# Three two-bank slots for the first MLP product and two banks for the second

### Which function is being tuned?

```python
def reference(x, ...):                       # x: (4, 16, 512, 512) f32
    # layer 0
    x = x + depthwise_conv3x3(x) + pos_b
    xt = tokens(x)                           # (4, 512*512, 16)
    y = aff(xt, alpha1, beta1, color1)
    xt = xt + window_attention(y) @ proj_w.T + proj_b   # 8x8 windows, 2 heads of 8
    h1 = gelu(aff(xt, alpha2, beta2, color2) @ fc1_w.T + fc1_b)   # 16 -> 64 channels
    xt = xt + (h1 @ fc2_w.T + fc2_b)                              # 64 -> 16 channels
    x = from_tokens(xt)
    # layers 1 to 3, each:
    x = x + conv3x3(relu(conv3x3(x) + b1)) + b2
    return x
```

### What does the change do?

The eight banks are divided anew: three slots of two banks each hold halves of the first product, and two single banks hold second products. Row n's two halves take slots 2n and 2n+1 modulo 3. The four first products of a row are issued together, and they wait for the first GELU of the row before; the second product of row n-1 is issued behind the first product of row n and waits for VectorE's read of row n-3. ScalarE takes the halves in the order 0, 1. There are three output buffers in place of two, and the loops of all engines are unrolled over three sets in place of one or two. The diff, without the bodies of the stores, in which only the buffer's index is renamed:

```diff
--- before.py
+++ after.py
@@ -826,6 +826,7 @@
 MSETS = IMAGES * BPI // SB
 MUNITS = MSETS * R // MROWS
 MROW = MUNITS * MROWS
+MRING = 3
 STORES = 16 * 3 * SB
 
 
@@ -835,125 +836,116 @@
     with ExitStack() as ctx:
         sb = lambda name, shape, dt=F32: ctx.enter_context(nc.sbuf_tensor("mlp_" + name, shape, dt))
         sem = lambda name: ctx.enter_context(nc.semaphore("mlp_" + name))
-        wide = ctx.enter_context(nc.psum_tensor("mlp_ps", [P, MROWS, PAIRS, W], F32))
+        wide = [ctx.enter_context(nc.psum_tensor(f"mlp_ps{i}", [P, 2, W], F32)) for i in range(MRING)]
+        narrow = [ctx.enter_context(nc.psum_tensor(f"mlp_out{i}", [P, W], F32)) for i in range(2)]
         fc2 = sb("fc2", [P, 2 * C])
         zt = [sb(f"z{s}", [P, MROWS, W]) for s in range(4)]
         hid = [sb(f"hid{s}", [P, PAIRS, W]) for s in range(2)]
-        yt = [sb(f"y{s}", [P, QC, QR, 2, R // QR // 2, QW]) for s in range(2)]
+        yt = [sb(f"y{s}", [P, QC, QR, 2, R // QR // 2, QW]) for s in range(MRING)]
         fc2_in = sem("fc2_in")
         z_in = [sem(f"z_in{s}") for s in range(4)]
-        y_out = [sem(f"y_out{s}") for s in range(2)]
+        y_out = [sem(f"y_out{s}") for s in range(MRING)]
         fc1_done, hid_ready, fc2_done, y_ready = sem("fc1_done"), sem("hid_ready"), sem("fc2_done"), sem("y_ready")
         block = ctx.enter_context(nc.Block())
 
-        def run(body, eng, last):
-
-            for u in range(4):
-                body(u, u % 4, 0, 0)
-            with eng.Fori(1, MSETS) as m:
-                for u in range(4):
-                    body(m * 4 + u, u, m, m)
-            for u in range(MUNITS, last + 1):
-                body(u, u % 4, MSETS - 1, u // 4)
+        def run(body, eng, per_set, drain=0):
+
+            n = MRING * per_set
+            for t in range(n):
+                body(t, t, 0)
+            rounds = MSETS // MRING
+            if rounds > 1:
+                with eng.Fori(1, rounds) as k:
+                    for j in range(n):
+                        body(k * n + j, j, k)
+            for t in range(rounds * n, MSETS * per_set + drain):
+                body(t, t % n, t // n)
 
         @block.sync
         def _(sp):
             sp.dma_start(fc2[:, :], fc2_d).then_inc(fc2_in, 16)
 
-            def move(u, s, m, k):
-                if within(u, 0, MUNITS):
-                    if within(u, 4, MUNITS):
-                        sp.wait_ge(y_ready, MROWS * (u - 3))
-                    sp.dma_start(zt[s][:, :, :], z[bass.ds(m * SB, SB)].rearrange("b (c r) w -> (b c) r w", r=R)[
-                        :, s * MROWS:(s + 1) * MROWS, :]).then_inc(z_in[s], 16)
-            run(move, sp, MUNITS - 1)
+            def move(u, j, k):
+                if within(u, 4, MUNITS):
+                    sp.wait_ge(y_ready, MROWS * (u - 3))
+                sp.dma_start(zt[j % 4][:, :, :], z[bass.ds((k * MRING + j // 4) * SB, SB)].rearrange("b (c r) w -> (b c) r w", r=R)[
+                    :, j % 4 * MROWS:(j % 4 + 1) * MROWS, :]).then_inc(z_in[j % 4], 16)
+            run(move, sp, R // MROWS)
 
         @block.gpsimd
         def _(pool):
             by_parity = y.rearrange("(q c) e t x -> e c q t x", c=C)
 
-            def store(m, s):
+            def store(m, j, k):
                 first = IP // 2 * (m // (BPI // SB)) + 2 * SB * (m % (BPI // SB))
                 pool.wait_ge(y_ready, R * (m + 1))
...
-            with pool.Fori(0, MSETS // 2) as k:
-                for s in range(2):
-                    store(k * 2 + s, s)
-            for s in range(2):
-                pool.wait_ge(y_out[s], STORES * MSETS // 2)
+                                       ).then_inc(y_out[j], 16)
+            run(store, pool, 1)
+            for s in range(MRING):
+                pool.wait_ge(y_out[s], STORES * len(range(s, MSETS, MRING)))
 
         @block.tensor
         def _(pe):
             pe.wait_ge(fc2_in, 16)
 
-            def fc2_row(n, r):
+            def fc1_row(n, j, k):
+                s, r = j // MROWS % 4, j % MROWS
+                if r == 0:
+                    pe.wait_ge(z_in[s], 16 * (k * MRING + j // R + 1))
+                if within(n, 1, MROW):
+                    pe.wait_ge(hid_ready, 2 * n - 1)
+                for p in range(PAIRS):
+                    rows = slice(p * 2 * C, (p + 1) * 2 * C)
+                    last = nc.tensor.matmul(wide[(2 * j + p // 2) % MRING][:, p % 2, :], w1[rows, p, :], zt[s][rows, r, :],
+                                            start=True, stop=True)
+                last.then_inc(fc1_done, 1)
+
+            def fc2_row(n, j):
                 pe.wait_ge(hid_ready, 2 * (n + 1))
+                if within(n, 2, MROW):
+                    pe.wait_ge(y_ready, n - 1)
                 for p in range(PAIRS):
-                    last = nc.tensor.matmul(wide[p * 2 * C:(p + 1) * 2 * C, r, 0, :], fc2[:, :], hid[r][:, p, :],
+                    last = nc.tensor.matmul(narrow[j % 2][p * 2 * C:(p + 1) * 2 * C, :], fc2[:, :], hid[j % 2][:, p, :],
                                             start=True, stop=True)
                 last.then_inc(fc2_done, 1)
 
-            def fc1_row(n, s, r, pairs):
-                for p in pairs:
-                    rows = slice(p * 2 * C, (p + 1) * 2 * C)
-                    last = nc.tensor.matmul(wide[:, r, p, :], w1[rows, p, :], zt[s][rows, r, :], start=True, stop=True)
-                last.then_inc(fc1_done, 1)
-
-            def unit(u, s, m, k):
-                for r in range(MROWS):
-                    n = u * MROWS + r
-                    if within(u, 1, MUNITS + 1):
-                        fc2_row(n - MROWS, r)
-                    if within(u, 0, MUNITS):
-                        if r == 0:
-                            pe.wait_ge(z_in[s], 16 * (k + 1))
-                        fc1_row(n, s, r, (2, 3, 1))
-                        if within(u, 1, MUNITS):
-                            pe.wait_ge(y_ready, n - MROWS + 1)
-                        fc1_row(n, s, r, (0,))
-            run(unit, pe, MUNITS)
+            def row(n, j, k):
+                if within(n, 0, MROW):
+                    fc1_row(n, j, k)
+                if within(n, 1, MROW + 1):
+                    fc2_row(n - 1, j - 1)
+            run(row, pe, R, 1)
 
         @block.scalar
         def _(act):
-            def unit(u, s, m, k):
-                if not within(u, 0, MUNITS):
-                    return
-                for r in range(MROWS):
-                    n = u * MROWS + r
-                    if within(u, 1, MUNITS):
-                        act.wait_ge(fc2_done, n - MROWS + 1)
-                    for half in (1, 0):
-                        act.wait_ge(fc1_done, 2 * n + (1 if half else 2))
-                        nc.scalar.activation(hid[r][:, 2 * half:2 * half + 2, :], wide[:, r, 2 * half:2 * half + 2, :], ACT.Gelu,
-                                             bias=b1[:, 0:1]).then_inc(hid_ready, 1)
-            run(unit, act, MUNITS - 1)
+            def row(n, j, k):
+                act.wait_ge(fc1_done, n + 1)
+                if within(n, 2, MROW):
+                    act.wait_ge(fc2_done, n - 1)
+                for half in range(2):
+                    nc.scalar.activation(hid[j % 2][:, 2 * half:2 * half + 2, :], wide[(2 * j + half) % MRING][:, :, :], ACT.Gelu,
+                                         bias=b1[:, 0:1]).then_inc(hid_ready, 1)
+            run(row, act, R)
 
         @block.vector
         def _(dve):
-            def row_pair(m, s, rp):
-                if rp == 0 and within(m, 2, MSETS):
-                    dve.wait_ge(y_out[s], STORES * (m // 2))
-                for r in range(MROWS):
-                    dve.wait_ge(fc2_done, R * m + MROWS * rp + r + 1)
-                    nc.vector.scalar_tensor_tensor(
-                        yt[s][:, :, r, rp % 2, rp // 2, :], wide[:, r, 0, :].rearrange("p (x c) -> p c x", c=QC), by[:, 0:1],
-                        zt[rp][:, r, :].rearrange("p (x c) -> p c x", c=QC), ALU.add, ALU.add).then_inc(y_ready, 1)
-
-            for s in range(2):
-                for rp in range(R // QR):
-                    row_pair(s, s, rp)
-            with dve.Fori(1, MSETS // 2) as k:
-                for s in range(2):
-                    for rp in range(R // QR):
-                        row_pair(k * 2 + s, s, rp)
+            def row(n, j, k):
+                s, rp = j // R, j % R // MROWS
+                if j % R == 0 and within(n, MRING * R, MROW):
+                    dve.wait_ge(y_out[s], STORES * k)
+                dve.wait_ge(fc2_done, n + 1)
+                nc.vector.scalar_tensor_tensor(
+                    yt[s][:, :, j % MROWS, rp % 2, rp // 2, :], narrow[j % 2][:, :].rearrange("p (x c) -> p c x", c=QC), by[:, 0:1],
+                    zt[rp][:, j % MROWS, :].rearrange("p (x c) -> p c x", c=QC), ALU.add, ALU.add).then_inc(y_ready, 1)
+            run(row, dve, R)
 
 
 def is_special(g):
```

(14 more changed lines are left out.)

### Where does the old version spend its time?

The page is one execution under the profiler, slowest core; times in us unless marked ns, Lnnn a source line. Parts: engine busy times, 40 slices in busy tenths (PEclk is TensorE's granted clock), DMA queues, the critical chain, the costliest instruction groups (busy, mean ns, idle before and its releaser), DMA issues. The chain is left out here.

```text
span 8496.3 us, 312301 instructions
## 1 busy us (share of the span) xinstructions
PE 7542.2 (89%) x134642; PEld 3836.1 (45%) x134642; DVE 4493.8 (53%) x5241; ACT 4439.8 (52%) x4967; POOL 1522.9 (18%) x2467
## 2 busy tenths in 40 slices
PE   5996888888888888888888999799989999888886
PEld 2442666666666666666663222233333333223232
DVE  2444766666666666666663333355545555344343
ACT  3553555555555555555555666444434444455554
POOL 1434111011111111111012444200000000122222
PEclk9997999999999999999999999999999999999998
DMA  9996444444444444444444666544444554466665
GB/s 262 275 283 171 143 134 132 132 134 133 135 134 132 131 132 132 135 133 132 130 133 120 156 156 155 136 154 155 157 144 144 156 155 157 139 178 182 173 178 155
DMA packets 1115583, 1318.45 MB, mean 155 GB/s; under 512 B 180176, under 2 KB 915152, under 8 KB 1098096
## 3 DMA queue, kind: packets, MB, share of 16 engines
q1 hardware_dynamic: 942064, 881.98, 37.4%
q0 software_dynamic: 135552, 402.80, 14.9%
q10 hardware_dynamic: 36864, 16.79, 0.9%
HBM read 688.88 MB, written 557.06 MB: 147 GB/s over the span
## 5 line engine op out<-in xcount | busy, mean ns | idle before, releaser
L708 ACT ACTIVATE at_probs<-at_ps_t 128x1024 f32<-128x1024 f32 x1024 | 1049.5, 1025 | 1405.0 <-PE at_ps_t L604 1403.5
L777 DVE TENSOR_REDUCE at_top<-at_ps_s 128x16 bf16<-128x1024 f32 x1024 | 1258.5, 1229 | 708.9 <-PE at_ps_s L588 697.3
L1044 PE MATMUL layer_ps<-layer_x_parts,layer_taps 128*128 128x512 f16 x4644 | 1179.6, 397 | 256.8 <-DVE layer_x_parts L1261 234.7
L1044 PE MATMUL layer_ps<-layer_h_parts,layer_taps 128*128 128x512 f16 x4644 | 1115.5, 381 | 12.4 <-DVE layer_y L1281 12.4
L1267 DVE TENSOR_TENSOR layer_h_parts<-layer_hidden,layer_h_parts 128x2048 f16<-128x2048 f32 (+1 forms) x195 | 443.8, 2276 | 950.4 <-ACT layer_h_parts L1232 950.4
L1220 ACT ACTIVATE layer_hidden<-layer_ps,layer_bias 128x2048 f32<-128x2048 f32 (+1 forms) x195 | 383.0, 1964 | 965.0 <-PE layer_ps L1044 965.0
L1044 PEld LDWEIGHTS layer_ps<-layer_x_parts,layer_taps 128*128 128x128 f16 x4644 | 425.1, 99 | 961.5 <-issue 342.6
L604 PE MATMUL at_ps_t<-at_qs,at_ks 98*64 98x128 f16 x16384 | 683.5, 226 | 102.6 <-issue 101.9
L1261 DVE TENSOR_TENSOR layer_x_parts<-layer_x,layer_x_parts 128x2176 f16<-128x2176 f32 (+1 forms) x195 | 468.5, 2402 | 578.4 <-ACT layer_x_parts L1212 578.3
L636 PE MATMUL at_ps_sums<-at_probs,at_sum_marks 128*32 128x64 f32 x32768 | 640.0, 223 | 116.0 <-issue 114.2
L935 ACT ACTIVATE mlp_hid<-mlp_ps,b 128x1024 f32<-128x1024 f32 x512 | 569.5, 1113 | 293.7 <-PE mlp_ps L907 293.3
(11 more groups left out here) (106 smaller groups left out, 9513.0 us busy)
## 6 DMA issues: line engine op xcount, KB each, us to landing
layer_x<-y SPq DMA_DIRECT2D x128, 1088.0 KB, 6.4
qk_scratch<-at_qk SPq DMA_DIRECT2D x256, 512.0 KB, 3.1
y<-layer_y POOLq DMA_DIRECT2D x248, 512.0 KB, 7.6
at_ks<-qk_scratch SPq DMA_DIRECT2D x3072, 32.0 KB
at_qs<-qk_scratch SPq DMA_DIRECT2D x1536, 64.0 KB
pos_x<-in_x SPq DMA_DIRECT2D x512, 128.0 KB, 9.1
y<-pos_y POOLq DMA_DIRECT2D x512, 128.0 KB, 6.9
at_x<-y SPq DMA_DIRECT2D x128, 512.0 KB, 4.6
```

Of the source, the lines that this page charges most:

```text
L708: nc.scalar.activation(probs[i % NPROBS][:, :, :], scores_t[:, :, :], ACT.Exp).then_inc(probs_ready, 1)
L777: nc.vector.tensor_reduce(top[half][:, :, w:w + 4].rearrange("q (h p) w -> q p w h", h=HEADS)[:, p:p + 2], scores[:, :, :].rearrange("q b ...
L1044: last = nc.tensor.matmul(out[:, t, :], taps[:, wpart, t // 2, shift, :], src[:, bank_slots(t, shift), part, 2:2 + QW], start=(shift == 0 ...
```

### What were the times without the change?

| | before |
|---|---|
| median of 3 runs | 8471.33 us (8462.7 to 8475.82) |
| profiled execution, its time | 8498.01 us |
| profiled execution, its span | 8496.3 us |
| TensorE matmul busy | 7542.2 us (89%) |
| ScalarE busy | 4439.8 us (52%) |
| VectorE busy | 4493.8 us (53%) |
| MLP: ScalarE GELU, line 935 | 512 calls, 1113 ns mean, 4527.0 to 5383.7 us (first and last start) |
| MLP: VectorE sum, line 946 | 256 calls, 1124 ns mean, idle before it 584.0 us, released by the second product |
| MLP: second product, line 900 | 2048 matmul records, 605 ns median |
| MLP: first product, line 907 | 2048 matmul records, 692 ns median |
| MLP: GpSimd waiting for the output rows | 294.4 us in 26 waits, 4600 to 5300 us |

### What did the forecast say?

TensorE's in-order queue was taken to bound the MLP stage; 256 x (3.37 - 2.4) saves about 248 us, less 15 to 20 us for traffic, giving 8240 us, range 8190 to 8310 us.

### Did it help?

The kernel now needs 2.9% less time.

The changed kernel took 8221.13 us (median of 4 runs, 8213.6 to 8232.06) against 8471.22 us for the kernel before (8462.7 to 8475.82): 250.1 us less, a ratio of 0.9707 with the 95% interval 0.969 to 0.9724.

What follows compares the result with a forecast made beforehand.

Steps and rivals of the forecast that it cites:

- The third buffer: Output buffers of the MLP stage: a third one, like the longer loops, should be worth almost nothing.
- The three pieces: TensorE's MLP row of 3.37 us: second product 1.00, three first products 1.32, the fourth alone 1.05, which the change removes.
- Four products together: First products on TensorE: four together should reach ScalarE after about 1.21 us, against 1.19 for three, 1.16 for one.
- The new loop: MLP row: first GELU 1.11 us, signal 0.06 to 0.1, next row's first product and signal 1.21, together about 2.4.
- TensorE's own need: TensorE's work per MLP row after the change: about 1.0 + 1.15 = 2.15 us.
- Traffic: MLP stage's DMA rises from 156 to 219 GB/s, 0.64 to 0.90 busy; held rows take 15 to 20 us off.
- A halved clock: TensorE's clock halves from waits for ScalarE: row about 4.4 us, kernel near 8735 us; held unlikely, slower overall 0.03.

### Why was the prediction right?

**The cause.** The kernel became faster because TensorE no longer waits, in 254 of 256 rows, for VectorE to read a second product out of the bank that a coming first product needs. Before, a row was a closed chain: second product to VectorE 1.14 us (4902.57 to 4903.71), VectorE's sum and its signal 1.18 us (to 4904.89), the fourth first product 1.05 us until the next second product (4905.94), 3.37 us. Two lines of the timeline before show VectorE's link and what it releases, a weight load of TensorE (PEld):

```profile
...
4903.71 1.12 DVE L946 SCALAR_TENSOR_TENSOR mlp_y<-mlp_ps,by,mlp_z 128x512 f32<-128x512 f32 x1 [2.24 <-PE mlp_ps L900]
...
4904.89 0.29 PEld L907 LDWEIGHTS mlp_ps<-mlp_z,w 32*128 32x128 f32 x2 [1.01 <-DVE mlp_y L946]
...
```

With banks of their own for the second products a row takes 2.37 us. When this one wait was put back into the changed kernel and nothing else, the row went back to 3.38 us and the kernel took 8492.15 us, against 8486.09 us for the kernel before on the same chip. So without the removal of this wait the three output buffers, the longer loops and the new order of the GELUs give nothing that can be seen. The third buffer isn't needed for the gain either: with two the changed kernel took 0.9703 of the time before, with three 0.9707. Whether the gain needs the new order of the GELUs or the longer loops was not tried.

**The three pieces.** The prediction read the row of before as three pieces in TensorE's queue, the second product 1.00 us, three first products 1.32 us with a wait for VectorE at their end, and the fourth alone 1.05 us, and took away the last. The sum was right. As an account of the cause it was one of two readings of the same 3.37 us, and the chain over VectorE is the better one: with the wait put into the changed kernel ahead of all four first products, so that no separate piece was left, a row still took 3.47 us and the kernel 1.0028 of the time before.

**Four products together.** Four were to reach ScalarE after 1.21 us, worked out from 1.19 us for three and 1.16 us for one. They take 1.21 us (4903.10 to 4904.31). That they go together is the other half of the gain's condition: with the fourth held back behind the other three by a semaphore of TensorE, VectorE having no part in it, a row took 3.53 us and the kernel 1.0062 of the time before. A wait for VectorE without a parting and a parting without VectorE each cost the whole gain; the new banks make both unnecessary. The Trainium skill, "TensorEngine Tiling (Array Packing)", section "Tiling Modes", says that different tiles can load weights and multiply in parallel. The rows agree: four products on four groups of 32 rows cost 0.05 us more than one.

**The new loop.** First GELU, signal, first product of the next row and signal were forecast at "about 2.4 us"; the trace has 1.17 + 1.21 = 2.38 us. That this loop of ScalarE and TensorE sets the row, and not ScalarE's load, is shown by two kernels that each leave out one bank of GELU a row. Taken from the second GELU, the row stayed at 2.37 us; taken from the first, it fell to 2.07 us, and the kernel to 0.9618 of the time before. TensorE's own need was put at 2.15 us and is this 2.07, at which its records covered 400.00 of 400 us.

**Traffic.** This is the mis-sized term. The prediction saw that the DMA engines would rise from 0.64 busy to 0.90 and took 15 to 20 us off for held rows. They rose to 0.85, at 220 GB/s, and loads took 5.5 us to land in place of 3.8 (the loads' lines from 4600 to 5100 us, before and after: how many, KB each, median us from issue to landing):

```profile
...
mlp_z<-z SPq DMA_DIRECT2D x74, 512.0 KB, 3.8
...
mlp_z<-z SPq DMA_DIRECT2D x106, 512.0 KB, 5.5
...
```

Yet the rows of that stretch average 2.38 us, 0.01 us over the undisturbed row, so at most 256 x 0.01 = 2.6 us were lost to held rows. A load has time to spare: the one issued at 4904.25 us is read first by the first product at 4915.06, 10.8 us or four and a half rows later, and the landing takes half of that. Only one first product of the stage, the very first, stood waiting for a load (10.2 us). What the stage lost besides lies at its ends: 616.6 us less 256 x 2.38 = 609.3 leaves 7 us for start and drain; from 4502 to 4509 us, after TensorE had stood 10 us for the first load, the granted clock was 0.50, the 1.2 GHz level, and a row's first products took 2.09 us in place of 1.14. The forecast of 8240 us was 19 us too high. The interval of the measured ratio is 14 us to either side, so that number alone would not show which term was off; the rows do. A row of 2.4 us in place of 2.38 was 5 us too much, the ends' 7 us were not foreseen, and these two nearly cancel; what is left is the 15 to 20 us for traffic against at most 2.6.

**The other side.** A halved clock, with rows of 4.4 us, was the strongest way to a slower kernel. It did not come: the granted clock was 1.00 from 4600 to 5100 us. It was still 1.00 in the kernel in which the wait ahead of all four products left TensorE's records covering only 307.63 of 500 us. The price of that way was somewhat too high as well: in the stage's first 7 us, at 0.50, first products took 2.09 us, second products 1.94, and a row 3.88 us (4505.35 to 4509.23).

**How the wait could be seen before.** In the profile before, TensorE's weight loads for the fourth first product stood about 1.01 us in nearly every row, each time released by VectorE's sum (254 times, 256.9 us in all; one of them is the second line above). Most of such a gap is TensorE still multiplying: its matmul records stood only 0.18 us before the same product. So the gap shows where the wait is; what it costs is read from the starts of the rows. The Trainium skill, "Perfetto Trace Analysis", section "Optimization Strategy", says that the same gap repeating for a stretch can mean too little SBUF or PSUM for the next tile. The runs agree as to PSUM: with the eight banks divided anew that gap is gone, and the weight loads of the first products now stand 1.15 us a row until ScalarE releases them.

### What carries over to other kernels?

When one PSUM bank takes the result of a second product while the next first product needs it, the reader of that bank is a link in the row's chain however idle its engine is; VectorE was busy for 233.56 of 700 us here. Add the links from one start to the same start of the next row; if they make the row's length, a bank of its own for the second product takes the reader out, and the gain is the row's length less the next loop, which is found the same way. Products that go out together must stay together: here a parting alone cost as much as the reader did. Only after that ask whether buffers and transfers can follow, and before taking time off for busy DMA engines look how many rows ahead the loads run.

### What did the runs show of the hardware?

The share of TensorE's busy time said little about how near it was to its limit. In the kernel before, where the fourth first product waits apart, its records covered 661.94 of 700 us (95%) at 3.37 us a row; in the changed kernel with the wait for VectorE put ahead of all four, they covered 307.63 of 500 us (62%) at 3.47 us a row, for the same products. Products that overlap count once, so packing them lowers the share without a gain, and waiting apart raises it.

A release cost more when all four first products of a row hung on it: with that wait ahead of all four, VectorE's sum ended at 4902.91 us and the four products started at 4903.06, 0.15 us later; in the kernel before the change, the sum ended at 4904.83 us and the fourth product started at 4904.89, 0.06 us later. Why is open, it was not tried further.

The DMA engines carried 253 GB/s at 0.93 busy in the changed kernel with the first GELU of each row over one bank, loads and stores mixed, with loads landing after 5.6 us, against 3.8 us at 154 GB/s before.
